# The second expert block of a three-stage layer: copies, fills and statistics take other places in their engines' order

## The edit

The copy of each group of transposes out of `spare` (`tail_take`) moves from the end of its step on ACT to the front of the step, ahead of the two GELUs. `FILL` and `PLACE` move on DVE from behind the step's `hidden_lo` to ahead of it, in both expert blocks. Statistics, moments and rows of the last batch's gate stand one step later in unit 0. No instruction is added or removed.

```diff
-        self.STATS = {(0, 2): (0, 4), (0, 3): (4, 8)}
-        self.MOMENTS = (0, 4)
-        self.ROWS = {(0, 5): (0, 4), (0, 6): (4, 8)}
+        self.STATS = {(0, 3): (0, 4), (0, 4): (4, 8)}
+        self.MOMENTS = (0, 5)
+        self.ROWS = {(0, 6): (0, 4), (0, 7): (4, 8)}
...
                     k = J * u + j
+                    if tail is not None and (u, j) in tail.TAKE:
+                        tail_take(tail, act, tail.TAKE[u, j], spare)
                     act.wait_ge(up_done, k + 1)
...
                         entry_weight_hi(entry, act, j)
-                    if tail is not None and (u, j) in tail.TAKE:
-                        tail_take(tail, act, tail.TAKE[u, j], spare)
...
                             route_split(r, dve, 1)
+                    if (u, j) == FILL:
+                        dve.wait_ge(r.counted, r.counted_first + DIGITS + 1)
+                        route_fill(r, dve, chain, at)
+                    if (u, j) == PLACE:
+                        dve.wait_ge(r.counted, r.counted_first + DIGITS + 2)
+                        route_place(r, dve, chain, 1, at)
...
                             gains(u + 1)
-                    if (u, j) == FILL:
-                        dve.wait_ge(r.counted, r.counted_first + DIGITS + 1)
-                        route_fill(r, dve, chain, at)
-                    if (u, j) == PLACE:
-                        dve.wait_ge(r.counted, r.counted_first + DIGITS + 2)
-                        route_place(r, dve, chain, 1, at)
```

## What the kernel has to compute

```python
def _L0_ffn_ref(x, gate_w, w1, w2):
    cap = int(EXPERT_CAPACITY * T / E)              # 2.0 * 1024 / 8 = 256
    scores = jnp.einsum('BTC,CE->BTE', x, gate_w)
    probs = jax.nn.softmax(scores, axis=-1)
    top_p, top_idx = jax.lax.top_k(jnp.transpose(probs, (0, 2, 1)), cap)
    xin = jnp.take_along_axis(x[:, None, :, :], top_idx[..., None], axis=2)
    h = jax.nn.gelu(jnp.einsum('BElC,ECH->BElH', xin, w1), approximate=False)
    y = jnp.einsum('BElH,EHC->BElC', h, w2) * top_p[..., None]
    return jnp.zeros((B, T, C), x.dtype).at[b_idx, top_idx].add(y)

x = x + 0.5 * _L0_ffn_ref(_layernorm(x), gate_w, w1, w2)
x = x + _L0_attn_ref(_layernorm(x), W1, b1, Wp, bp)
x = x + 0.5 * _L0_ffn_ref(_layernorm(x), gate_w, w1, w2)
```

## Where the time went without the edit

| | |
|---|---|
| time, median of 3 runs | 1719.15 us (1718.92 to 1719.8) |
| the profiled execution's own time | 1718.21 us |
| its span in the profile | 1716.5 us |
| PE busy | 1514.3 us (88%) |
| DVE busy | 1171.2 us (68%) |
| ACT busy | 871.5 us (51%) |
| POOL busy | 493.0 us (29%) |
| granted clock of TensorE, mean | 0.909 |

### One profiled run, no edit

One profiled execution on the slowest core, in us unless ns is written; L12 is line 12 of the kernel. 1 busy time (PEld: TensorE's weight loads), 2 busy tenths in 40 slices (PEclk: granted clock), 3 DMA queues, 4 the chain that ended last, 5 costly groups with the idle time before them and its releaser, 6 DMA issues. The chain is left out here.

```text
span 1716.5 us, 29446 instructions
## 1 busy us (share of the span) xinstructions
PE 1514.3 (88%) x10384; PEld 1089.7 (63%) x10384; DVE 1171.2 (68%) x3642; ACT 871.5 (51%) x1706; POOL 493.0 (29%) x453
## 2 busy tenths in 40 slices
PE   3499999999966888988999889988977899999996
PEld 2278889999953434443445444543456788899996
DVE  7687765667526787787776877777757678556651
ACT  1165665576620545534554445434436566656663
POOL 2123454445440121111210121112112334544453
PEclk8589999999985889988899889988689999999998
DMA  7345545465325332235323233333005544435552
GB/s 240 100 148 128 128 122 145 99 161 148 60 43 97 86 87 63 62 87 135 63 62 82 79 76 74 71 80 87 26 14 173 118 128 115 121 92 135 124 124 25
DMA packets 103185, 172.06 MB, mean 100 GB/s; under 512 B 11200, under 2 KB 83776, under 8 KB 99904
## 3 DMA queue, kind: packets, MB, share of 16 engines
q1 hardware_dynamic: 78464, 136.08, 29.2%
q0 software_dynamic: 24576, 34.10, 11.5%
HBM read 123.48 MB, written 50.59 MB: 101 GB/s over the span
## 5 line engine op out<-in xcount | busy, mean ns | idle before, releaser
L1847 ACT ACTIVATE expo_a<-bankB_a 128x1024 f32<-128x1024 f32 (+3 forms) x384 | 299.1, 810 | 317.9 <-PE bankB_a L1774 315.7
L1160 DVE TENSOR_TENSOR h_lo<-act_f,h_hi 128x512 fp32r<-128x512 f32 x256 | 177.1, 692 | 241.8 <-ACT h_hi L1113 241.0
L1757 PE MATMUL bankA_a<-sk_a,sq_a 63*128 63x512 f32 (+3 forms) x768 | 252.0, 460 | 66.8 <-DVE first_top_a L1934 22.8
L1111 ACT ACTIVATE act_f<-up 128x512 f32<-128x512 f32 x256 | 155.0, 606 | 292.9 <-PE up L1003 291.9
L1020 PE MATMUL down<-w_hi,h_hi 128*128 128x256 f32 x1024 | 294.4, 288 | 0.0
L1020 PE MATMUL down<-w_lo,h_hi 128*128 128x256 f32 x1024 | 290.2, 283 | 0.0
L1020 PE MATMUL down<-w_hi,h_lo 128*128 128x256 f32 x1024 | 290.2, 283 | 0.0
L1757 PEld LDWEIGHTS bankA_a<-sk_a,sq_a 63*128 63x128 f32 x768 | 120.3, 208 | 250.6 <-DVE first_top_a L1934 104.8
L1682 POOL TENSOR_SCALAR_AFFINE_SELECT expo_a<-expo_a 128x512 f32<-128x512 f32 x128 | 81.6, 639 | 549.2 <-ACT expo_a L1847 549.2
L1003 PE MATMUL up<-xs_hi,w_hi 128*128 128x512 f32 x512 | 210.8, 412 | 3.7 <-DVE xs_lo L1138 3.7
L1003 PE MATMUL up<-xs_lo,w_hi 128*128 128x512 f32 x512 | 204.2, 399 | 0.0
(11 more groups left out here) (232 smaller groups left out, 2337.2 us busy)
## 6 DMA issues: line engine op xcount, KB each, us to landing
w_in<-in_L_ffn_w_dram SPq DMA_DIRECT2D x60, 1024.0 KB, 5.5
table<-row_n SPq DMA_DIRECT2D x8, 1056.0 KB, 5.7
row_n<-x SPq DMA_DIRECT2D x8, 1024.0 KB, 10.2
sq_a<-q_rows SPq DMA_DIRECT2D x32, 256.0 KB, 5.3
sk_a<-k_rows SPq DMA_DIRECT2D x32, 256.0 KB, 7.1
xin<-in_L_attn_x_dram SPq DMA_DIRECT2D x4, 1024.0 KB, 9.4
q_rows<-qk_hi_a SPq DMA_DIRECT2D x16, 256.0 KB
q_rows<-qk_lo_a SPq DMA_DIRECT2D x16, 256.0 KB
```

Of the source, the lines that this page charges most:

```text
L1111: act.activation(act_f[:, j % 2, :], up[:, j % 2, :], ACT.Gelu)
L1160: dve.tensor_tensor(h_lo[:, k % HR, :], act_f[:, j % 2, :], h_hi[:, k % HR, :].bitcast(F32), ALU.subtract).then_inc(h_ready, 1)
L1757: pe.matmul(bankA[:, k, 0:k1 - k0], sq[rows, slot(g, b), h % 2, qt * P:(qt + 1) * P], sk[rows, slot(g, b), h % 2, k0:k1], start=True, stop ...
L1847: ringB.emptied(act.activation(ex[:, i % NX, p:G:2, 0:HALF - cols(i)], bankB[:, p, :, 0:HALF - cols(i)], ACT.Exp, scale=SCALE))
```

## Timing with the edit

| | before | changed |
|---|---|---|
| time, median of 20 runs each | 1719.11 us (1705.62 to 1731.95) | 1707.0 us (1696.33 to 1722.23) |
| the profiled execution's own time | 1718.21 us | 1710.97 us |
| its span | 1716.5 us | 1709.3 us |
| PE, DVE, ACT, POOL busy | 1514.3, 1171.2, 871.5, 493.0 us | 1516.0, 1170.8, 872.2, 494.5 us |
| granted clock of TensorE, mean | 0.909 | 0.906 |

What follows compares the result with a forecast made beforehand. PE was taken to set the end in the second expert block, its stops moving everything behind. 1719.15 - 6.1 (copies) - 1.4 (fill) = 1711.6 us, other terms zero; range 1708.8 to 1715.2 us.

Steps and rivals of the forecast that it cites:

- The copies, forecast 6.1 us: Second expert block, unit 1: copies at the front of their steps end most of PE's 6.6 us of stops on `spare`.
- The forecast residue of 0.5 us at the second copy: Second block, near 1327.3 us: the second copy still comes behind the scalings, leaving PE a stop of about 0.5 us.
- The fill ahead of `hidden_lo`, forecast 1.4 us: Second expert block: the earlier fill takes away PE's wait of 1.4 us at the list, since DVE was idle there.
- The place step and the first block's two steps stop nobody on PE, so I give them nothing.: Place step, and the first expert block's fill and place: moving them ahead of `hidden_lo` gains nothing.
- The later rows, forecast zero, at worst 1.4 us lost: Second block, end of unit 0: rows of 1.38 us precede the index, against 1.4 us less DVE work earlier.
- The load that ACT awaits moves along: ACT's 4.32 us wait at 1360.71 us: the load follows the probabilities, about 6 us earlier, so the gain stays.
- The rival by which this load would eat the gain: Load stays, takes back 6.1 us; with late rows and lower clock near 1721 us; slower by over 0.2% given 0.03.

## Looking back

### Why the prediction was right in its direction and too low in its size

The main cause is what the forecast named: TensorE's (PE's) stops in unit 1 of the second expert block, where it waited for ScalarE (ACT) to copy the PSUM bank `spare`. Moving those copies alone to the front of their steps shortened that stretch from 31.03 to 24.60 us, 6.4 us, and the kernel to 0.996 of its time before (0.9936 to 0.9984). With the whole change but the copies put back, the stretch took 33.80 us against 24.94 us. The time after was forecast as 1711.6 us, a gain of 7.5 us within 3.9 to 10.3 us; measured were 1707.0 us, a gain of 11.3 us (8.1 to 14.6) by the ratio.

- **The copies, forecast 6.1 us.** In the two traces of before and after the stretch is 6.09 us shorter: 6.4 us less 0.3 us for a new stop, on the index that VectorE (DVE) writes behind the later rows. The forecast residue of 0.5 us at the second copy was 0.6 us. What the forecast left out is that such stops can cost more than their own length. The profiled execution of before, from which the sum was made, had its clock at 1.00 throughout the stretch. In four further executions with the copies at the back it was 0.95, 0.90, 0.90 and 0.90, and the stretch 31.4 to 33.8 us long. The mean of the five is 32.5 us, so by these few traces the copies gave back about 7.6 us against the 24.9 us of the changed kernel.
- **The fill ahead of `hidden_lo`, forecast 1.4 us.** PE's stop in unit 5 of the second block, at the list, went. Moving the fill gave 1.56 us where the clock did not fall, shown with the second block's fill and place moved alone. This stop, too, was followed by a lower clock in two of four executions that had it (24.41, 24.41, 25.75 and 25.95 us, mean 25.1 us, against 22.9 us without), about 2.3 us as a mean.
- **"The place step and the first block's two steps stop nobody on PE, so I give them nothing."** This step failed, by 0.45 us. In the first block the place had stood ahead of DVE's remainder of the next rows, and PE waited 0.3 us for that one; with the first block's two steps moved alone, that stretch was 0.45 us shorter.
- **The later rows, forecast zero, at worst 1.4 us lost.** This term was mis-sized, and on the other side of zero. The later rows did cost a stop of 0.3 us on the index, but the lighter steps ahead of them brought PE 0.65 us forward in unit 0 when they were moved alone (21.16 to 20.51 us; its wait there for DVE's remainder of the next rows fell from 1.22 to 0.63 us), and 0.85 us in the changed kernel; over the executions of all kernels unit 0 took 20.5 us with them later and 21.3 us without.
- **The load that ACT awaits moves along.** It did: ACT waited 4.32 us for it before and 4.35 us after, 5.6 us sooner, and PE's stop behind it stayed at 2.1 us. The rival by which this load would eat the gain fell.

So the mechanism was right, and the steps that failed are terms of the sum. Two that were put at zero gave 0.45 us (the first block's two steps) and 0.85 us (the later rows), and the fill gave 0.16 us more than its 1.4 us: in the two traces the gain is 8.95 us, still within the forecast range. The rest, up to the measured 11.3 us, is not settled. By the means over the traces the copies and the fill gave back 7.6 and 2.3 us instead of 6.1 and 1.4 us, since a stop sometimes costs clock; with 0.45 and 0.8 us that makes 11.1 us, an estimate from one to five executions for each term. The range's lower end had no place for such an extra. Against that stands the timing of the kernel before, whose median was 2 to 3 us lower on two other occasions.

The clocks on record narrow this down. Every timed run has a mean granted clock, and over the runs of all these kernels a run took about 1.1 us more for each 0.001 of clock that it lacked (a straight line with this one slope and a level for each kernel; what follows from it is an estimate, with twice the standard error). What a stop costs in clock is then largely taken out. At equal clock the changed kernel lies 9.8 us below before (1.2 us either way), the copies alone 7.7 us (1.5), the second block's fill and place alone 2.1 us (1.6), the later rows alone 0.4 us (1.5) and the first block's fill and place alone not below it (1.4): the parts add up to the whole, and to somewhat more than the 8.95 us of the traces. The mean clock itself was 0.911 in the changed kernel and 0.911 before. The 2.2 us that the traces suggest for clock would be 0.002 of it, which these runs can neither show nor exclude.

The part that the two traces do not share, 1.95 us in the attention stage against the change, is not shown to be its doing: that stage's code is untouched, only the first block's fill and place come ahead of it, and it took between 827.1 and 841.6 us in eight executions. With that part alone the kernel took 1.0012 of the time before (0.9985 to 1.0039), so a gain of 3 us or more from there lies outside the interval.

### What to carry to other kernels

An engine that executes in order hands a shared buffer back only when it comes to that instruction, so a copy for which the limiting engine waits belongs at the front of a step, ahead of work that waits for the limiting engine itself. Here the middle of the step left 2.6 us of stops, the back 6.6 us, the front 0.6 us. A term that is put at zero because nobody seems to wait deserves a look at the list of waits in every stage that the edit touches: PE's wait of 0.3 us in the first block stood there. When costing a stop of TensorE, look at more than one execution, since the clock that may fall behind it does not fall in every trace.

### What the runs showed of the hardware

The granted clock fell behind stops that were short and apart. With the copies at the back PE stopped twice for 2.4 us within some 7 us (and once or twice for less than 1 us after that), and in four of five executions the granted clock went down to 0.50 (1.2 GHz) for some microseconds after a stretch in which PE had been busy for only part of the time; in one execution the same stops left it at 1.00. One stop of 1.4 us at the list was followed by a fall in two of four executions, one of 2.1 us on `tries` in five of eight, one of 1.8 us with the copies in the middle by none in its single execution. Where the second block's instructions are those of before, the fall cost 2.2 us in unit 1 and 1.5 us at the list (33.27 against 31.03 us, 25.95 against 24.41 us); a smaller fall in unit 1, to 0.95, went with 0.4 us (31.44 us). Behind the stop on `tries`, the kernel before and that with the copies alone at the front show both outcomes:

```profile
1347.07:1372.42 25.35, 23.24 (x171) 20.85 (x170) 17.35 (x61) 16.40 (x36) 11.33 (x9) 0.93 0.63 169
```

```profile
1338.39:1362.26 23.87, 21.73 (x172) 19.46 (x170) 16.39 (x57) 16.41 (x36) 11.03 (x9) 1.00 0.60 169
```

Of these 1.5 us PE lost 0.8 us again at the next transposes, where it had come early.

The Trainium skill says in "TensorE: Matmul & The Clock Gate", Part 1, that "the default state is throttled, and activity releases the throttle", and of a kernel's start that the number of slow matmuls there varies from run to run of one kernel. These traces agree with the first: in stretches B and C, which begin at a clock of 1.00, it fell only behind stops, and was back at 1.00 after PE had worked (with the copies put back, PE was busy for 2.00 of 2 us at a clock of 0.56, and the next 2 us show 1.00). They show the second in the middle of a kernel: with the same instructions in the second block the clock fell in one execution (0.90 in B) and not in another (1.00).

The Trainium skill's "Perfetto Trace Analysis", section Identifying Performance Opportunities, reads a gap that repeats on the engine that should be saturated as a possible sign that there is not enough SBUF or PSUM for the next tile. The gaps at the single bank `spare` were of that kind, and here all but 0.6 of their 6.6 us went by order alone; a second bank was not tried.
